# Two products of the graph layers as three single-pass products of split parts, in a kernel of four layers

### Which function is being tuned?

```python
# layer 0
aggregated = jnp.einsum('bnm,bmd->bnd', adj, x)
h = (1.0 + eps) * x + aggregated
h = jax.nn.relu(h @ W1 + b1) @ W2 + b2
# layer 1 (x is now the normed sum of layer 0)
dist = sq[:, :, None] + sq[:, None, :] - 2.0 * jnp.einsum('bnd,bmd->bnm', s, s)
A = jnp.exp(-dist) * mask           # mask is adj
msg = jax.nn.relu(x @ w_msg.T + b_msg)
x_nmp = jnp.einsum('bnm,bmd->bnd', A, msg)
x_in = jnp.concatenate([x_conv, x_nmp], axis=-1)
# gates of a GRU from x_in and x; x_conv is a 17-tap convolution of x
```

### What was edited?

The aggregation of graphs 2 to 15 and the message product of all graphs become three fp32r matmuls per chunk (`mm3`). The high parts of `adj`, `xk` and `AT` are copies on ACT, their low parts subtractions on POOL; the high part of `msg` is the ReLU on ACT, in place of the one on POOL, and its low part a new instruction on DVE. The parts of `adj` and `xk` for graph t+2 are made in iteration t, those of `AT` and `msg` in the iteration that uses them. The new tiles take the memory of five more adjacency slots, so that ten graphs are loaded again after the loop, in two groups.

```diff
@@ -150,11 +150,16 @@
             whhp = pair("whh", [P, 3 * D])
             w2s = tmp.enter_context(nc.sbuf_tensor("w2s", [P, 2, D], F32))
             wmsg = tmp.enter_context(nc.sbuf_tensor("wmsg", [P, D], F32))
-        WSLOTS = 5
+            adjp = pair("adj", [P, C, N])
+            xkp = pair("xk", [P, C, D])
+            ATp = pair("AT", [P, C, N])
+            msgp = pair("msg", [P, C, D])
+        WSLOTS = 10
+        EARLY = 6
         RING = B - WSLOTS
 
         def adj_slot(b):
-            return (b + RING - WSLOTS) % RING + WSLOTS
+            return (b + 2 * RING - WSLOTS) % RING + WSLOTS
 
         adj = sb("adj", [P, B, C, N])
 
@@ -363,10 +376,14 @@
         def iterations(eng, iteration):
 
             iteration(0, 0, True, False)
-            with eng.Fori(0, (B - 2) // 2) as i:
+            with eng.Fori(0, (B - 4) // 2) as i:
                 iteration(i * 2 + 1, 1, False, False)
                 iteration(i * 2 + 2, 0, False, False)
-            iteration(B - 1, 1, False, True)
+            for t in range(B - 3, B):
+                iteration(t, t % 2, False, t == B - 1)
+
+        def splits_ahead(t):
+            return not (isinstance(t, int) and t > B - 3)
 
         s_ET = sem("s_ET")
         s_ETc = sem("s_ETc")
@@ -543,10 +563,10 @@
                     load_x(t + 1)
                 if first:
                     sp.wait_ge(s_split, N_SPLIT)
-                if not first:
-                    if not last:
-                        sp.wait_ge(s_adj, 16 * t)
-                        load_adj(t + 1)
+                if splits_ahead(t):
+                    sp.wait_ge(s_adj, 16 * (t + 1))
+                    load_adj(t + 2)
+                if not first:
                     store_x2(t - 1)
                     store_wh(t - 1)
 
@@ -565,10 +585,11 @@
             load_ebc(0, 0, s_ebcC)
             sp.dma_start(whk[:].rearrange("p c d -> p (c d)"), wh_dram[0]).then_inc(s_whl, 16)
             sp.wait_ge(s_gate, GATES * B)
-            with sp.Fori(0, WSLOTS) as i:
-                sp.dma_start(adj[:, i], adj_t[i].rearrange("(c p) i -> p c i", p=P)).then_inc(s_adj2, 16)
             sp.wait_ge(s_ebcC, 16)
             load_ebc(1, 1, s_ebcC)
+            for lo, hi, s in ((0, EARLY, s_adj2), (EARLY, WSLOTS, s_adj3)):
+                with sp.Fori(lo, hi) as i:
+                    sp.dma_start(adj[:, i], adj_t[i].rearrange("(c p) i -> p c i", p=P)).then_inc(s, 16)
 
             store_x2(B - 1)
 
@@ -656,10 +677,21 @@
                     pool.tensor_tensor(c1p[1][:, k, 0:n], whole[:, 0:n], c1p[0][:, k, 0:n].bitcast(F32),
                                        ALU.subtract).then_inc(s_c1l, 1)
 
-            def relu_msg(b):
-                pool.wait_ge(s_msgb, b + 1)
-                pool.tensor_tensor(gate[:], zero[:], zero[:], ALU.add)
-                pool.tensor_scalar(msg[:], msg[:], 0.0, None, ALU.max).then_inc(s_msgr, 1)
+            def adj_low(b):
+                for c in range(C):
+                    pool.wait_ge(s_adh, C * (b - 2) + c + 1)
+                    pool.tensor_tensor(adjp[1][:, c, :], adj[:, adj_slot(b), c, :], adjp[0][:, c, :].bitcast(F32),
+                                       ALU.subtract).then_inc(s_adl, 1)
+
+            def xk_low(b):
+                pool.wait_ge(s_xkh, b - 1)
+                pool.tensor_tensor(xkp[1][:], xk[:], xkp[0][:].bitcast(F32), ALU.subtract).then_inc(s_xkl, 1)
+
+            def AT_low(b):
+                for c in range(C):
+                    pool.wait_ge(s_ah, C * b + c + 1)
+                    pool.tensor_tensor(ATp[1][:, c, :], AT[:, c, :], ATp[0][:, c, :].bitcast(F32),
+                                       ALU.subtract).then_inc(s_al, 1)
 
             def root(n, b, tiles):
                 pool.wait_ge(s_st[n], STAT_STEPS * (b + 1))
@@ -669,13 +701,20 @@
 
             def iteration(t, p, first, last):
                 c1_low(t)
+                if not first and splits_ahead(t):
+                    adj_low(t + 2)
                 if not first:
                     root(2, t - 1, nb)
-                relu_msg(t)
                 if not last:
                     make_xb(t + 1)
+                AT_low(t)
+                if not last:
                     root(1, t + 1, na)
                     x1_low(t + 1, 1 - p)
+                if splits_ahead(t):
+                    if first:
+                        adj_low(t + 2)
+                    xk_low(t + 2)
 
             make_xb(0)
             root(1, 0, na)
@@ -779,6 +818,20 @@
                 act.copy(x1p[p][0][:], bank[3][:]).then_inc(s_x1T, 1)
                 act.copy(x1T[:, p, :], bank[3][:]).then_inc(s_x1T, 1)
 
+            def adj_high(b):
+                act.wait_ge(s_agg, b)
+                act.wait_ge(s_adj, 16 * b)
+                for c in range(C):
+                    act.copy(adjp[0][:, c, :], adj[:, adj_slot(b), c, :]).then_inc(s_adh, 1)
+
+            def xk_high(b):
+                act.wait_ge(s_x, 16 * (b + 1))
+                act.copy(xkp[0][:], xk[:]).then_inc(s_xkh, 1)
+
+            def AT_high(b, c):
+                act.wait_ge(s_A, C * b + c + 1)
+                act.copy(ATp[0][:, c, :], AT[:, c, :]).then_inc(s_ah, 1)
+
             def x2_t(b):
                 act.wait_ge(s_x2t, b + 1)
                 act.copy(x2T, bank[6 if isinstance(b, int) and b == B - 1 else 5][:]).then_inc(s_x2T, 1)
@@ -798,13 +851,24 @@
                     act.copy(c1p[0][:, k, 0:L - k], c1d[:, k, 0:L - k]).then_inc(s_c1T, 1)
                 act.wait_ge(s_c1T, 4 * t + 1)
                 act.copy(c1p[0][:, 2, :], c1_phases()[1]).then_inc(s_c1T, 1)
+                if not first and splits_ahead(t):
+                    adj_high(t + 2)
                 for c in range(C):
                     act.wait_ge(s_dist, C * t + c + 1)
                     if not first:
                         act.wait_ge(s_nmp, t)
                     act.activation(AT[:, c, :], bank[DIST[c]][:], ACT.Exp).then_inc(s_exp, 1)
+                act.wait_ge(s_msgb, t + 1)
+                if not first:
+                    act.wait_ge(s_nmp, t)
+                act.activation(msgp[0][:], msg[:], ACT.Relu).then_inc(s_mh, 1)
+                if first:
+                    adj_high(t + 2)
+                AT_high(t, 0)
                 if not last:
                     hidden(t + 1)
+                for c in range(1, C):
+                    AT_high(t, c)
                 if not first:
                     x2_t(t - 1)
                 act.wait_ge(s_cvx, 2 * (t + 1))
@@ -828,6 +892,8 @@
                 act.activation(trT[:], bank[4][:], ACT.Tanh, bias=half_b[:, 0:1], scale=0.5).then_inc(s_tr, 1)
                 act.wait_ge(s_gate, GATES * t + 3)
                 act.activation(tzT[:], bank[5][:], ACT.Tanh, bias=half_b[:, 1:2], scale=0.5).then_inc(s_tz, 1)
+                if splits_ahead(t):
+                    xk_high(t + 2)
                 act.wait_ge(s_gru, 6 * t + 2)
                 act.activation(nT[:], nT[:], ACT.Tanh,
                                bias=col[:, CI["b_ih_n"]:CI["b_ih_n"] + 1]).then_inc(s_n, 1)
@@ -1121,6 +1187,9 @@
                                   ALU.add).then_inc(s_msgb, 1)
                 if not last:
                     make_h0(t + 1)
+                dve.wait_ge(s_mh, t + 1)
+                dve.scalar_tensor_tensor(out=msgp[1][:], in0=msg[:], scalar=0.0, in1=msgp[0][:].bitcast(F32),
+                                         op0=ALU.max, op1=ALU.subtract).then_inc(s_msgr, 1)
                 for c in range(C):
                     if c == 2 and not first:
                         finish_x2(t - 1)
@@ -1345,11 +1414,14 @@
                 masked(t, 2)
                 masked(t, 3)
 
-            dve.wait_ge(s_adj2, 16 * WSLOTS)
+            dve.wait_ge(s_adj2, 16 * EARLY)
             for c in range(2):
                 third_leaky(0, c)
             third(0, True, False)
-            with dve.Fori(1, B - 1) as t:
+            with dve.Fori(1, EARLY) as t:
+                third(t, False, False)
+            dve.wait_ge(s_adj3, 16 * (WSLOTS - EARLY))
+            with dve.Fori(EARLY, B - 1) as t:
                 third(t, False, False)
             third(B - 1, False, True)
             third_stats(B - 1)
@@ -1482,6 +1554,13 @@
                 if not alone:
                     pe.wait_ge(s_adj, 16 * b)
                 pe.wait_ge(s_x, 16 * (b + 1))
+                if not (isinstance(b, int) and b < 2):
+                    pe.wait_ge(s_xkl, b - 1)
+                    for c in range(C):
+                        pe.wait_ge(s_adl, C * (b - 2) + c + 1)
+                        ins = mm3(bank[4][:], [x[:, c, :] for x in xkp], [a[:, c, :] for a in adjp], c == 0, c == C - 1)
+                    ins.then_inc(s_agg, 1)
+                    return
                 for c in range(C):
                     if alone:
                         pe.wait_ge(s_chunk[c], 16)
@@ -1588,10 +1667,10 @@
                 conv(2, 7, TAPS).then_inc(s_cv, 1)
                 if not first:
```

(17 more changed lines are left out.)

### What did one profiled run look like?

How to read it: one execution, slowest core, us unless ns; L and a number is a source line. 1 busy time by engine, 2 the same in 40 slices (tenths; PEclk the granted TensorE clock), 3 DMA queues, 4 the chain that set the end, 5 groups by cost and what they waited for, 6 DMA issues and landing times.

```text
span 869.9 us, 15579 instructions
## 1 busy us (share of the span) xinstructions
PE 832.1 (96%) x4705; PEld 638.3 (73%) x4705; DVE 695.8 (80%) x1852; ACT 442.0 (51%) x855; POOL 364.2 (42%) x419
## 2 busy tenths in 40 slices
PE   9899999999999999999999989668999999999995
PEld 7668768768768768768768768658777778776663
DVE  5958878878878878877877875799799999758896
ACT  1243343343343343343343343398888888378883
POOL 0532432432432432432432431101766666259996
PEclk9999999999999999999999999856999999999999
DMA  7022022022022022022022000250122234133432
GB/s 253 17 73 87 12 97 87 10 96 88 9 96 77 20 96 88 9 96 86 11 96 91 5 25 24 98 208 10 41 83 90 91 76 141 61 121 120 136 98 61
DMA packets 49216, 67.06 MB, mean 77 GB/s; under 512 B 3680, under 2 KB 21920, under 8 KB 49056
## 3 DMA queue, kind: packets, MB, share of 16 engines
q1 hardware_dynamic: 48752, 66.53, 23.6%
q10 hardware_dynamic: 432, 0.15, 0.1%
HBM read 49.86 MB, written 16.81 MB: 77 GB/s over the span
## 4 chain that ended last, share of the span: by engine, by line
PE 35%; issue 25%; DVE 18%; POOL 12%; ACT 9%; DMA 1%; POOLq 0%; DVEq 0%; SPq 0%; ACTq 0%
PE bank L1459 18%; PE wide L1459 5%; PE bank L1680 3%; ACT zT L869 2%; POOL c_lo L656 2%; POOL msg L662 2%; ACT AT L869 2%; PE bank L1463 2%; POOL xk L640 2%; PE bank L1465 2%; PE bank L1464 2%; DVE AT L1132 2%; PE bank L1469 1%; DVE Sx L1105 1%; DVE x2k L101 1%
## 5 line engine op out<-in xcount | busy, mean ns | idle before, releaser
L1463 PE MATMUL bank<-c_hi,conv_hi 128*128 128x256 f32 x416 | 122.7, 295 | 1.4 <-POOL c_lo L656 1.4
L1465 PE MATMUL bank<-c_hi,conv_lo 128*128 128x256 f32 x416 | 118.2, 284 | 0.0
L1464 PE MATMUL bank<-c_lo,conv_hi 128*128 128x256 f32 x416 | 117.9, 283 | 0.0
L1463 PEld LDWEIGHTS bank<-c_hi,conv_hi 128*128 128x128 f32 x416 | 79.7, 192 | 11.6 <-issue 7.1
L1464 PEld LDWEIGHTS bank<-c_lo,conv_hi 128*128 128x128 f32 x416 | 79.7, 192 | 0.6
L1465 PEld LDWEIGHTS bank<-c_hi,conv_lo 128*128 128x128 f32 x416 | 79.4, 191 | 0.0
L805 ACT ACTIVATE AT<-bank 128x512 f32<-128x512 f32 x48 | 27.1, 606 | 95.2 <-PE bank L1459 95.2
L708 POOL TENSOR_SCALAR zT<-AT,c,d 128x512 f32<-128x512 f32 x64 | 55.9, 878 | 44.2 <-DVE AT L1303 23.7
L87 POOL TENSOR_TENSOR na_y<-na_v,power 128x4 f32<-128x4 f32 x16 | 16.5, 1029 | 108.1 <-DVE na_v L81 108.1
L699 POOL TENSOR_TENSOR AT<-AT,hidT 128x512 f32<-128x512 f32 x32 | 40.7, 1271 | 48.1 <-ACT hidT L861 48.1
L1164 DVE SCALAR_TENSOR_TENSOR nT<-trT,ghT 128x512 f32<-128x512 f32 x16 | 11.1, 693 | 60.7 <-ACT trT L828 60.7
(11 more groups left out here) (301 smaller groups left out, 2354.2 us busy)
## 6 DMA issues: line engine op xcount, KB each, us to landing
adj<-adj_t SPq DMA_DIRECT2D x20, 1024.0 KB, 6.8
xk<-x_tok SPq DMA_DIRECT2D x16, 256.0 KB, 2.9
xT<-x_fm SPq DMA_DIRECT2D x16, 256.0 KB, 3.0
x_dram<-c1w SPq DMA_DIRECT2D x16, 256.0 KB, 2.0
wh_dram<-whk SPq DMA_DIRECT2D x16, 256.0 KB, 2.1
ebc<-ei_dram SPq DMA_DIRECT2D x16, 256.0 KB, 3.5
whk<-wh_dram SPq DMA_DIRECT2D x16, 256.0 KB, 2.8
hp_dram<-nT SPq DMA_DIRECT2D x16, 256.0 KB, 2.0
```

Source lines behind the costliest of these rows:

```text
L1463: pe.matmul(out_, w[0], x[0], start=start, stop=False)
L1464: pe.matmul(out_, w[0], x[1], start=False, stop=False)
L1465: return pe.matmul(out_, w[1], x[0], start=False, stop=stop)
```

### How long did it take before?

| what | value |
|---|---|
| time, median of 3 runs | 870.84 us (870.18 to 871.44) |
| the profiled execution | 871.72 us, span 869.9 us |
| stretch from 26.8 to 591 us (the loop): PE busy | 545.1 us of 564.2 us |
| same stretch: DVE, ACT, POOL busy | 443.7, 225.7, 178.0 us |
| same stretch: granted TensorE clock | 0.97 of full speed |
| stretch from 591 to 650 us: DMA share | 0.17 |
| one iteration (a root of the norm on POOL starts at 307.90, the next at 340.44 us) | 32.5 us |

### What happened to the run time?

New time over old: 1.0699, so slower.

The changed kernel takes 931.75 us (median of 4 runs, 931.22 to 932.1) against 870.8 us: a ratio of 1.0699, 95% interval 1.0681 to 1.0718. It is 61 us slower, nearly all of it in the loop. The root of the first norm on POOL, once an iteration, marks the iterations: from the first to the last of the 16 it is 481.6 us before and 540.2 us after. The interval from the second root to the third is 38.1 us instead of 31.4 us; the twelve intervals after that last 36.70 us on average instead of 32.54 us; the last interval, in which no parts of `adj` are made any more, lasts 33.66 us instead of 32.49 us. Behind the loop the two kernels run alike: layer 2's first row maximum comes at 613.6 us before and 674.0 us after, 60.4 us later, so the ten reloaded slots cost nothing that can be seen.

The account below looks back on a forecast made before the run. PE (TensorE) was taken to bound the loop. Per iteration 27.5 us plus 0.7 (`msg`), 1.5 (contention), 2.8 (last low part) and 0.7 (matmuls) made about 33.2 against 32.5 us, some 10 us over 15 iterations: 880 us, range 858 to 900.

Parts of the forecast that it names:

- TensorE bounds the kernel in the loop: In the loop, TensorE was taken as the engine that sets the time, busy for 545 of 564 us.
- A split product takes 2.8 us instead of 3.4 us: Four-chunk products on TensorE: twelve fp32r passes save about 0.6 us a product, about 19 us at best over 30 products.
- The way to a faster kernel: Loop: DVE and POOL hardly disturb each other, the chain stays shorter than PE's work, PE keeps its saving; 854 us, faster 0.27.
- The copy and the subtraction behind the last `AT` stand in the path: Before the message product's last chunk: ACT copy 0.6 us, POOL subtraction 1.3 us; 2.8 us with queue, then 0.7 us matmuls.
- DVE has no idle time between the end of the gates and `AT`: On DVE from gates to `AT`, added work or slowing lengthens the iteration; 1 to 2 us counted there.
- The low part of `msg`: New DVE instruction ahead of `AT`, claimed to add 0.7 us to each iteration.
- Contention costs 1 to 2 us: DVE beside POOL's two-input work, judged from `AT` products of 2.38 against 1.28 us; entered as 1.5 us an iteration.
- Only 0.7 us more an iteration, 10 us in all: Whole loop iteration: about 33.2 us against 32.5 us now, some 10 us more over 15 iterations.
- TensorE's slack of 1.7 us: Before the change, time from the last `AT` product's end on DVE (337.6 us) to the message product's start (339.3 us).
- The reload costs nothing: Reloading five more adjacency slots falls where DMA stands nearly idle, so it was claimed to add no time.

### Why the direction was right and the size was not

The main cause: in each iteration of the loop POOL subtracts four 128x512 tiles (the low parts of the adjacency) beside the serial VectorE steps that prepare the distances. Three of the seven VectorE instructions there became 0.84 to 0.91 us longer each, 2.6 us together, and the loop closes through VectorE. Without just these subtractions the kernel took 894.35 us instead of 931.75 us (the kernel before, timed beside each, took 872.24 and 870.8 us). The other 20 us are what the split message product costs by itself: with the aggregation alone put back to fp32 the kernel took 890.83 us against 871.07 us. By the traces they are 0.6 us an iteration for the new low part of `msg` on VectorE, and 0.5 us for a cast that now has POOL's addition to `xk` as its neighbour. With the message product alone put back, and with it POOL's old order, the cast was short again.

The two parts do not simply add. With the message product alone put back to fp32 the kernel took 934.31 us, no less than 931.75 us. VectorE had 1.1 us less to do there, but in ten of twelve iterations TensorE's mean granted clock was 0.91 instead of 0.95 and the iteration 37.5 us instead of 36 us.

Point by point:

- TensorE bounds the kernel in the loop, it is busy for 545 of 564 us: this step failed. It is nearly full, but the loop closes through VectorE: finish of the first norm, transpose, gates, state, the steps for the distances, the hidden layer's input, the four `AT` products, the next norm. In the kernel before, with 1.7 us less of TensorE's work an iteration, the iteration stayed at 32.5 us and the time at 870.48 against 872.24 us. The sign was in the trace before: the weight load for the transpose of the finished norm waited 0.45 us in each of 15 iterations.
- A split product takes 2.8 us instead of 3.4 us, 19 us in all at best: the duration was right (2.83 us measured; thirty times 0.6 us are 18 us). By the run with 1.7 us less of TensorE's work it was worth nothing in the kernel before.
- The way to a faster kernel (VectorE and POOL hardly disturb each other and TensorE keeps its saving, 854 us) was wrong on both counts: the disturbance is the main cost, and TensorE's saving alone brings nothing.
- The copy and the subtraction behind the last `AT` stand in the path, 2.8 us, and 0.7 us of matmuls behind them: wrong. TensorE's matmuls waited for them once in the whole loop, for 0.3 us, and the same holds with the aggregation alone back in fp32, where the wait for the distances is gone. The waits are for the distances (2.26 us) and for the norm (0.89 us), which stand elsewhere in TensorE's order. Counting this chain is how the forecast came to "slower" at all, so part of the direction was luck.
- DVE has no idle time between the end of the gates and `AT`, so what slows or lengthens it counts: right, and the core of it. The low part of `msg` was put at 0.7 us and costs 0.6 us.
- Contention costs 1 to 2 us, 1.5 us in the sum: the term that was mis-sized. It is 2.6 us in the distance steps and 0.5 us in the cast, 3.1 us. I took the slow-down from one pair of `AT` products and did not lay POOL's new 6.3 us over the list of VectorE instructions that stand there: three of the seven steps lie in that stretch.
- Only 0.7 us more an iteration, 10 us in all: 3.8 to 4.6 us more in each of twelve, 6.7 us in the one before them, 61 us in all. The forecast let TensorE's slack of 1.7 us and its shorter product pay for most of what VectorE loses; on a loop that closes through VectorE neither counts.
- The reload costs nothing: right, layer 2 starts 60.4 us later, as much as the whole kernel got longer.

A cost the forecast did not name is TensorE's clock. It waits 2.26 us for the last distance step, and then 3 to 7 us pass at a granted clock near 0.50 (1.2 GHz). With matmuls of ones in that gap the clock from 100 to 500 us rose from 0.93 to 1.00, and the kernel took 929.35 us: 2 to 4 us of the loss.

Moved to another place in POOL's order, behind the root of the first norm, the same subtractions gave 946.57 us. They then slowed the finish of the norm (0.34 to 0.81 us each) and TensorE waited 3.4 us for that. Whether any place in the iteration is harmless stays open.

### What carries over to other kernels?

A busy share of 96% does not prove that an engine sets the pace of a loop: look for a short wait that returns in every iteration with the same releaser, and follow that one round the loop. Before moving elementwise work to GpSimd, lay its duration over the VectorE instructions that will stand beside it, and count those that lie on the loop at the pace of GpSimd's instructions: here three of 0.55 to 0.75 us took 1.4 to 1.7 us each, beside instructions of 1.57 us. Instructions that read PSUM did not suffer here, so it matters which ones stand there. "VectorE idles here" is not enough for a free place; what comes next on VectorE must not be awaited either.

### What did the runs show of the hardware?

Beside POOL's two-input additions and subtractions a VectorE instruction with two SBUF inputs took 1.66 us instead of 0.75 us, a `TENSOR_SCALAR` with a single SBUF input 1.39 us instead of 0.55 us, and a cast from SBUF to SBUF 1.33 us instead of 0.82 us; POOL's own took 1.57 us instead of 1.28 us. Beside POOL's ReLU, which has one SBUF input, the same cast took 0.82 us. VectorE's instructions that read PSUM stayed as they were beside POOL: the four statistics of the second norm took 0.88 us in both kernels, and in the changed one they stand beside POOL's last subtraction for `adj`. Nor does every instruction with one SBUF input suffer: the four statistics of the first norm read SBUF and took 0.88 us in both kernels, in the changed one beside POOL's subtractions for `AT`. The Trainium skill, page "SBUF — State Buffer", section "Who interferes with whom", says that a VectorE instruction with two SBUF inputs contends with a GpSimd instruction that reads SBUF. The Trainium skill, same page, section "Summary: rules for kernel authors", says that the second of the two to issue is then blocked until the first has finished. The trace agrees: with POOL's instructions back to back, the VectorE steps came at 1.7, 1.4 and 1.6 us, the pace of POOL's. On the scalar forms and the cast the Trainium skill, same page, section "Who interferes with whom", says that `cast` and `tensor_scalar` can enter a mode that takes the port pair shared with GpSimd. The 1.39 us and the 1.33 us fit that, but no run shows which mode they ran in.

Behind TensorE's wait of 2.3 us the granted clock stood near 0.50 for some 3 us in one iteration of the changed kernel and for some 7 us in the next. Both lengths occur in the kernel with the fp32 message product too, the longer one in ten of twelve iterations; why it is now one and now the other is not settled. The Trainium skill, page "TensorE: Matmul & The Clock Gate", section "What's actually happening", says that the clock follows how busy the engine has been recently; the trace agrees, with a delay: the drop comes after the idle time, when the engine is already busy again (0.15 of 2.00 us busy at a clock of 1.00, then 2.00 of 2.00 us busy at 0.95, then the same at 0.50).
